# A transformer layer on eight cores: the order inside a pair of slots, and the order of the opening

## The chip, the cores and the metric

The kernel runs on the 8 cores of one Trainium2 chip, each with its own four of the 32 batches; nothing is exchanged between cores. A core has TensorE (PE: matrix products and transposes, results in one of eight PSUM banks), VectorE (DVE), ScalarE (ACT), GpSimd (POOL), SyncE (SP), and 16 DMA engines that serve all DMA queues. The engines run their own instruction streams and meet at semaphores. The metric is the device time of the slowest core in microseconds.

## The reference

One layer, x of shape (32, 256, 128):

```python
# attention: 16 heads of 8, relative positions clipped at 64
q, k, v = split_heads(layernorm(x) @ W_qkv + b_qkv)
pe_k, pe_v = rel_emb_k[dist], rel_emb_v[dist]        # dist = clip(j - i, -64, 64) + 64
attn = softmax(q/sqrt(8) @ k.T + einsum('bhqd,qkd->bhqk', q/sqrt(8), pe_k))
x = x + (attn @ v + einsum('bhqk,qkd->bhqd', attn, pe_v)) @ W_out + b_out
# 8 experts, the best 2 of them weighted by a softmax
y = layernorm(x)
w = top2_softmax(y @ gate)
x = x + sum_n w[..., n] * ((silu(y @ w0[n]) * (y @ w1[n])) @ wo[n])
```

## The kernel before

**Work and slots.** A core has 4 batches of 256 rows, that is 8 windows of 128 query rows. A *slot* is two heads of one window: 8 slots a window, 64 in all. The stream of every engine is a loop over pairs of slots (`for slot in range(0, SLOTS, 2)`), and each engine's order inside a pair is written out by hand. Half-slots (`hs`, two to a slot) place the work of whole batches: `PRE` and `POST` name the half-slot of each step relative to a batch's first slot, and `chain(hs)`, called at four points of a pair, issues what is due there.

**Attention of a slot.** TensorE computes scores into the banks SA and SB, and, six slots ahead (`LEAD`), the logits of the relative positions into RB and a second bank. VectorE (`take_logits`) and ScalarE copy these into `lrow`; SP stores them to `lscr` in DRAM (`store_logits`) and loads them shifted by one place a row into `bias` (`load_bias`). VectorE adds scores and bias and takes the row minimum (`head_logits`, L1010, two operations a slot), ScalarE takes the exponentials (L854), TensorE transposes them into the bank PT (`transposes`, L605), ScalarE copies PT to `pT` (`take_pT`, L869). Of the pair `slot`, `slot + 1` the transposes issued are those of `slot - 2` and `slot - 1`. There is one bank PT: each copy must be done before the next transposes, and before the next pair's logits.

**Once a window.** `value_products` (L622, 96 small products, bank GX) follow the last transposes of a window, at the end of the pairs 8, 16, 24, ... 64. In the following pair VectorE masks them (`own_rows`, L1021) and TensorE forms the context (`context`, L639 and L642, bank GX).

**Once a batch**, all through the bank LX: `CN_T`, `OUT_PROJ` (with VectorE's `residual`, `sums` and GpSimd's root), `NORM2`, then `XS`: TensorE transposes the normalised rows `xn2` into LX (L769), ScalarE copies them to `xs` (L910) and `xw_hi` (L914), GpSimd forms `xw_lo`. `GATE` (L776) multiplies `xs` by the gate. `STACK0` to `STACK3` prepare the next batch but one's heads.

**Experts.** 32 pairs of batch and expert, `j`, begin at slot 28, one hidden half a slot: `hidden(j, 0)` (6 products, bank H0) in the pair's first part, `hidden(j, 1)` (bank H1) in its second. ScalarE takes `tanh` (L876), VectorE `silu` (L1092) and `gated` (L1098). `output(j)` (L680, 8 products, in the bank GX, or LX in slots 2 of eight) follows a pair later, and VectorE's `add_expert` (L1110) adds it to the rows. The function `output_last` says in which pairs the output stands at the pair's end and not in its middle: in slots 4 and 6 of eight. The order in a pair on TensorE, with what belongs to the change:

```python
scores_and_logits(slot); stacks; hidden(j, 0); chain(2*slot)
transposes(slot - 2); chain(2*slot + 1)
output, unless output_last(slot)
hidden(j, 1); chain(2*slot + 2); fills; transposes(slot - 1); chain(2*slot + 3)
output, if output_last(slot); value_products; context
```

and on VectorE: `head_logits(slot)`, the late `add_expert` of the pair before, `own_rows`, `take_logits`, stacks, `head_logits(slot + 1)`, two `chain`s, the other `add_expert`, `silu`, `chain`, `gated`, `chain`. From slot 66 on only experts are left (the tail), with more banks and the output two pairs later.

**The opening.** SP loads the rows, `ek_win`, constants, writes `vscr`, four zero pads of `lscr` and then waits for `vscr` and loads 1 MB of value windows (L311, into `pT`'s late half). GpSimd fills `zeros`, `bias` (two fills, L370 and L371), forms the first batch's reciprocal deviations (`rstd_1(0)`), fills `val` (L428), and later forms `evt` (`value_rows`, L405). VectorE takes the statistics (`sums(0)`), forms `ek_s` (L1120), then `normalise(0)` (L968), then the rest of `ek` (L1124, L1127). TensorE bridges waits with products of zeros (`keep_busy`, L687): 9 ahead of the first transposes, 10 behind the first projection. Then come `qk_hi`, `qk_lo` (L1130), four stacks (L501, L502), the logits of six slots and the first pair's scores.

## Time and profile before

| | |
|---|---|
| time, median of 3 runs | 263.95 us (263.31 to 266.94) |
| profiled execution, its own time | 261.75 us |
| its span, slowest core | 259.2 us (cores: 254.3 to 259.2) |
| busy: TensorE, VectorE, ScalarE, GpSimd | 82%, 69%, 53%, 17% of the span |
| mean granted TensorE clock, all cores | 0.941 to 0.970 of full |
| chain that ended last | PE 59%, DMA 12%, DVE 9%, ACT 9%, issue 9% |

The page gives one execution on its slowest core, from the first to the last instruction; the execution's own time is 2.55 us longer than that span. A share of busy time is a mean over stages with different limits; a clock of 1.00 is 2.4 GHz, 0.50 is 1.2 GHz. "issue" is time in which an engine waited for nothing that the profile shows.

### The profile page before, as it was taken

To read this page: it belongs to the slowest core of one execution; us is meant where nothing else is said; L and a number is where in the kernel's file an instruction comes from. 1 tells how busy PE (TensorE), PEld (TensorE's weight loads), DVE (VectorE), ACT (ScalarE), POOL (GpSimd) and SP (SyncE) were. 2 spreads that over 40 slices of the span, in tenths; PEclk is the share of its full clock that TensorE was granted. 3 is DMA by queue.
4 is the path that set the end of the run, shared out by engine and by line. 5 is a ranking of instruction groups with operands and counts; after the bars stand their busy time and mean duration, and the time that the engine had idled before them with its cause. 6 is when DMAs were issued, how large, how long until landed. Compare 5 with 4: busy or idle time off the path is not lost.

```text
span 259.2 us, 7629 instructions; the slowest of 8 cores (254.3 to 259.2 us)
## 1 busy us (share of the span) xinstructions
PE 212.9 (82%) x2941; PEld 179.8 (69%) x2949; DVE 179.6 (69%) x599; ACT 138.4 (53%) x299; POOL 43.5 (17%) x60
## 2 busy tenths in 40 slices
PE   6661787896796898989878799889978998979994
PEld 1340554673674687788767797778868888979994
DVE  1561976636755579877967759686986677578984
ACT  1230679678557676766755547557744562232220
POOL 7141524222734110011101100000011000011000
PEclk9795599999999999999999799999997999999999
DMA  6957779879889737536663527746570000000000
GB/s 148 291 139 194 186 193 210 229 183 237 253 230 254 176 98 186 155 94 154 148 132 63 110 71 149 160 95 134 162 178 9 0 23 4 3 0 4 20 0 20
DMA packets 43699, 33.01 MB, mean 127 GB/s; under 512 B 1936, under 2 KB 43280, under 8 KB 43536
## 3 DMA queue, kind: packets, MB, share of 16 engines
q1 hardware_dynamic: 43232, 32.01, 49.9%
q10 hardware_dynamic: 432, 0.53, 0.9%
q8 instruction: 23, 0.38, 0.6%
q14 instruction: 12, 0.10, 0.1%
HBM read 18.38 MB, written 14.17 MB: 126 GB/s over the span
## 4 chain that ended last, share of the span: by engine, by line
PE 59%; DMA 12%; DVE 9%; ACT 9%; issue 9%; SPq 0%; DVEq 0%; ACTq 0%
PE pt_b L605 7%; DMA bias<-lscr 7%; PE gx_b L639 6%; PE h_b L665 5%; PE gx_b L680 4%; PE gx_b L622 4%; ACT prob L854 4%; PE h_b L667 4%; PE h_b L666 4%; DMA lscr<-lrow 3%; PE sa_b L554 3%; PE h_b L687 3%; PE rb_b L680 3%; PE gx_b L642 2%; ACT pT L869 2%
## 5 line engine op out<-in xcount | busy, mean ns | idle before, releaser
L854 ACT ACTIVATE prob<-sneg,nmax 128x256 f32<-128x256 f32 x128 | 57.7, 502 | 8.8 <-DVE nmax L1010 8.8
L869 ACT ACTIVATE pT<-pt_b 128x512 f32<-128x512 f32 x64 | 38.2, 596 | 38.7 <-PE pt_b L605 38.4
L1010 DVE CUSTOM_DVE_ANT_0 sneg<-sa_b,bias 128x256 f32<-128x256 f32 x64 | 24.5, 421 | 39.8 <-PE sa_b L554 28.8
L605 PE MATMUL pt_b<-small_sb,prob 128*128 128x128 f32 x256 | 41.4, 286 | 2.6 <-ACT pT L869 1.1
L605 PEld LDWEIGHTS pt_b<-small_sb,prob 128*128 128x128 f32 x256 | 30.1, 145 | 9.9 <-issue 7.7
L665 PE MATMUL h_b<-xw_hi,w_hi 128*128 128x256 f32 x104 | 33.9, 326 | 0.5 <-DVE ffn L1092 0.4
L667 PE MATMUL h_b<-xw_hi,w_lo 128*128 128x256 f32 x104 | 29.6, 285 | 0.0
L666 PE MATMUL h_b<-xw_lo,w_hi 128*128 128x256 f32 x104 | 29.5, 284 | 0.0
L554 PE MATMUL sa_b<-qk 32*128 32x256 f32 x64 | 16.6, 336 | 11.2 <-DVE nmax L1010 8.1
L1010 DVE CUSTOM_DVE_ANT_0 sneg<-sb_b,bias 128x256 f32<-128x256 f32 x64 | 24.3, 416 | 0.0
L639 PE MATMUL gx_b<-pT,val 128*32 128x128 f32 x512 | 21.7, 283 | 2.1 <-DVE mown L1021 2.1
L665 PEld LDWEIGHTS h_b<-xw_hi,w_hi 128*128 128x128 f32 x104 | 19.8, 190 | 3.3 <-DVE ffn L1092 1.2
L680 PE MATMUL gx_b<-wo_sb,ffn 128*128 128x128 f32 x160 | 21.5, 277 | 0.4 <-DVE resid L1110 0.4
L876 ACT ACTIVATE ffn<-h_b 128x512 f32<-128x512 f32 x26 | 15.3, 588 | 11.9 <-PE h_b L667 11.9
L1092 DVE SCALAR_TENSOR_TENSOR ffn<-ffn,h_b 128x512 f32<-128x512 f32 x26 | 17.7, 680 | 5.7 <-ACT ffn L876 5.5
L554 PEld LDWEIGHTS sa_b<-qk 32*128 32x128 f32 x64 | 9.8, 190 | 16.7 <-DVE nmax L1010 7.9
L680 PEld LDWEIGHTS gx_b<-wo_sb,ffn 128*128 128x128 f32 x160 | 19.4, 191 | 1.0 <-DVE resid L1110 0.9
L666 PEld LDWEIGHTS h_b<-xw_lo,w_hi 128*128 128x128 f32 x104 | 20.0, 192 | 0.0
L1021 DVE TENSOR_TENSOR mown<-gx_b,own 128x1024 f32<-128x1024 f32 x16 | 18.8, 1217 | 1.6 <-PE gx_b L622 1.6
L667 PEld LDWEIGHTS h_b<-xw_hi,w_lo 128*128 128x128 f32 x104 | 19.9, 191 | 0.0
L1098 DVE TENSOR_TENSOR ffn<-ffn,h_b 128x512 f32<-128x512 f32 x26 | 17.8, 686 | 0.8
L622 PE MATMUL gx_b<-pT,evt 128*32 128x64 f32 x768 | 12.4, 220 | 7.1 <-ACT pT L869 4.7
(160 smaller groups left out, 470.1 us busy)
## 6 DMA issues: line engine op xcount, KB each, us to landing
lscr<-lrow SPq DMA_DIRECT2D x32, 384.0 KB, 4.8
bias<-lscr SPq DMA_DIRECT2D x32, 384.0 KB, 5.8
lscr<-pT SPq DMA_DIRECT2D x4, 256.0 KB, 6.6
pT<-vscr SPq DMA_DIRECT2D x1, 1024.0 KB, 7.9
ffn<-w SPq DMA_DIRECT2D x4, 256.0 KB, 6.8
wo_sb<-w SPq DMA_DIRECT2D x4, 256.0 KB, 6.9
wo_sb<-wo SPq DMA_DIRECT2D x4, 256.0 KB, 5.7
resid<-x SPq DMA_DIRECT2D x4, 128.0 KB, 6.0
```

The lines of the kernel that those rows point to most:

```text
L554: return mm(SCORE[s % 2][:, S * i:S * i + S], qk[rows, b % 2, g, 0, P * c:P * c + P], qk[rows, b % 2, g, 1, :], start=True, stop=True)
L605: last = tr(PT[:, S * kc + P * i:S * kc + P * i + P], prob[:, s % 4, i, P * kc:P * kc + P], ident)
L622: last = mm(GX[32 * m:32 * m + 32, 64 * a:64 * a + 64], evt[:, c, at, :], pT[:, w % 2, kc, :, 4 * t:4 * t + 4], start=(k == 0), stop=(k == ...
L639: mm(GX[32 * m:32 * m + 32, P * g:P * g + P], val[:, b % 2, kc, 4 * g + m, :], pT[:, w % 2, kc, 4 * g + m, :], start=(kc == 0), stop=False)
L665: mm(o_m, w01_hi[:, i, e, cols], xw_hi[:, b % 2, :], start=True, stop=False)
L666: mm(o_m, w01_hi[:, i, e, cols], xw_lo[:, b % 2, :], start=False, stop=False)
L667: last = mm(o_m, w01_lo[:, i, e, cols], xw_hi[:, b % 2, :], start=False, stop=True)
L680: last = mm(OUTB[k][:, D * c:D * c + D], act_of[j % RING][:, S * m + P * c:S * m + P * c + P], wo_sb[:, e, m, :], start=(m == 0), stop=(m ...
L854: f(prob[:, s % 4, i, :], sneg[:, s % 2, i, :], ACT.Exp, bias=nmax[:, s % 2, i:i + 1], scale=-1.0).then_inc(s_exp, 1)
L869: f(pT[:, w % 2, :, h0:h0 + 5:4, :], PT[:, :].rearrange("p (c h q) -> p c h q", c=NC, h=2), ACT.Copy).then_inc(s_pt, 1)
L1010: V.tensor_tensor_reduce(out=sneg[:, s % 2, i, :], in0=SCORE[s % 2][:, S * i:S * i + S], in1=bias[:, q % 4, 2 * (s % 2) + i, col:col + S], ...
L1021: V.tensor_tensor(mown[:, 4 * half:4 * half + 4, :, :].rearrange("p a h (e q) -> p (a h) e q", e=4), GX[:, S * half:S * half + S].rearrang ...
```

## The change

In a pair, TensorE's `hidden(j, 1)` moves from ahead of `transposes(slot - 1)` to behind them. The output stands in the middle of every pair (`output_last` goes). VectorE's `gated` of a pair moves into the next pair, behind `head_logits(slot)`, and `add_expert` always runs in the pair of its output. `XS` is placed one half-slot earlier: ahead of `transposes(slot - 2)` on TensorE and of their copy on ScalarE. In the opening, `normalise(0)` moves ahead of `ek_sign` and `ek_s`; GpSimd fills `val` first, and `bias` only when the rows are normalised; the value load moves to ScalarE's queue, behind the copy of `sel`; the zero products behind the projection are 7, not 10; `take_logits` of slot 6 moves ahead of the first `head_logits`.

```diff
--- before.py
+++ after.py
@@ -45,7 +45,7 @@
 
 PRE = {"SUMS": (-16, 0), "NORM": (-14, 0), "ROWS_T": (-12, 0), "PROJECT": (-11, 0), "HI_LO": (-10, 0),
        "STACK0": (-8, 0), "STACK1": (-8, 0), "STACK2": (-6, 0), "STACK3": (-4, 0), "VALUES": (-9, 0)}
-POST = {"CX0": (14, 0), "CX1": (22, 0), "CN_T": (23, 1), "OUT_PROJ": (24, 1), "NORM2": (25, 1), "XS": (26, 1),
+POST = {"CX0": (14, 0), "CX1": (22, 0), "CN_T": (23, 1), "OUT_PROJ": (24, 1), "NORM2": (25, 1), "XS": (26, 0),
         "GATE": (27, 1), "GATE_SUM": (28, 0), "WEIGHTS": (28, 1)}
 EV_AT = 9
 CTX_AT = (11,11)
@@ -55,7 +55,7 @@
 WO_SLOT = 20
 CONST_SLOT = 2
 FFN_SLOT = 28
-BUSY = (9, 10)
+BUSY = (9,7)
 
 FILL = {s_: (0, 0, 4) for s_ in range(2, FFN_SLOT, 2)}
 
@@ -91,12 +91,6 @@
     if j >= J_TAIL:
         return 2 * (j % 2)
     return 1 if WO_SLOT_OF[j] % SL == (EV_AT + 1) % SL else 0
-
-
-def output_last(s):
-
-
-    return s < NS and s % SL not in ((EV_AT - 1) % SL, (CTX_AT[0] - 1) % SL)
 
 
 def heads_of(n):
@@ -307,8 +301,6 @@
 
             for k in range(4):
                 sp.dma_start(lscr[k, :, :, 0:P], zv).then_inc(s_lm[k // 2], 16)
-            sp.wait_ge(s_vscr, 48)
-            sp.dma_start(ev_raw, value_windows()).then_inc(s_evw, 16)
 
             def store_logits(q):
                 sp.wait_ge(s_ld, q + 1)
@@ -367,8 +359,7 @@
             gp_.memset(zeros_f, 0.0).then_inc(s_zero, 1)
             gp_.memset(mhalf[:, :], -0.5).then_inc(s_mh, 1)
             gp_.memset(rsel[:, HD:VS], 0.0).then_inc(s_rsel, 1)
-            gp_.memset(bias[:, :, :, 0:R], 0.0).then_inc(s_bz, 1)
-            gp_.memset(bias[:, :, :, R + WIN:BW], 0.0).then_inc(s_bz, 1)
+            gp_.memset(val[:, :, :, :, :], 0.0).then_inc(s_val0, 1)
 
             def rstd_1(b):
                 gp_.wait_ge(s_mv, b * 2 + 2)
@@ -425,7 +416,10 @@
 
             gp_.wait_ge(s_mh, 1)
             rstd_1(0)
-            gp_.memset(val[:, :, :, :, :], 0.0).then_inc(s_val0, 1)
+
+            gp_.wait_ge(s_xn, 2)
+            gp_.memset(bias[:, :, :, 0:R], 0.0).then_inc(s_bz, 1)
+            gp_.memset(bias[:, :, :, R + WIN:BW], 0.0).then_inc(s_bz, 1)
             gp_.wait_ge(s_evw, 16)
             gp_.wait_ge(s_small, 16)
             value_rows(0)
@@ -795,19 +789,15 @@
                 if slot == CONST_SLOT:
                     far_out()
                 chain(2 * slot + 1)
-                if not output_last(slot):
-                    for j in WO_AT.get(slot, []):
-                        output(j)
-                for h in HALVES.get(slot + 1, []):
-                    hidden(*divmod(h, 2))
+                for j in WO_AT.get(slot, []):
+                    output(j)
                 chain(2 * slot + 2)
                 keep_busy(fill[2], H0)
                 if 2 <= slot < NS + 2:
                     transposes(slot - 1)
+                for h in HALVES.get(slot + 1, []):
+                    hidden(*divmod(h, 2))
                 chain(2 * slot + 3)
-                if output_last(slot):
-                    for j in WO_AT.get(slot, []):
-                        output(j)
                 if slot + 1 in EV:
                     value_products(EV[slot + 1])
                 for part in CTX.get(slot + 1, []):
@@ -884,6 +874,8 @@
             take_xnT(0)
             act.wait_ge(s_sel, 16)
             f(sel[:, :, :].rearrange("p g m -> p (g m)"), sel_f, ACT.Copy).then_inc(s_selc, 1)
+            act.wait_ge(s_vscr, 48)
+            act.dma_start(ev_raw, value_windows()).then_inc(s_evw, 16)
             hi_parts(0)
             take_stack(0, 0, H0)
             take_logits(1, PT)
@@ -1112,6 +1104,7 @@
 
 
             sums(0)
+            normalise(0)
             dve.wait_ge(s_first, 16)
             dve.wait_ge(s_ekw, 16)
             V.tensor_tensor(ek_sign[:, :], mask[:, 0:1], mask[:, 1:2], ALU.subtract).then_inc(s_sign, 1)
@@ -1119,7 +1112,6 @@
             for c in range(NC):
                 V.tensor_scalar(ek_s[:, c, :], ek_w[:, c, :], ek_r[:, c:c + 1], ek_sign[:, 0:1], ALU.subtract,
                                 ALU.mult).then_inc(s_ekc, 1)
-            normalise(0)
             for c in range(NC):
                 V.tensor_scalar(ek_w[:, c, :], ek_w[:, c, :], ek_r[:, c:c + 1], mask[:, 1:2], ALU.subtract,
                                 ALU.mult).then_inc(s_ekc, 1)
@@ -1166,15 +1158,17 @@
                     sums(SUMS[hs])
 
             for slot in range(0, SLOTS, 2):
+                if slot == 0:
+
+                    take_logits(LEAD)
                 if slot < NS:
                     head_logits(slot)
-                if output_last(slot - 2):
-                    for j in WO_AT.get(slot - 2, []):
-                        add_expert(j)
+                for h in HALVES.get(slot - 1, []):
+                    gated(h // 2)
                 if slot - 1 in EV:
                     own_rows(EV[slot - 1], 0)
                     own_rows(EV[slot - 1], 1)
-                if slot + LEAD < NS:
+                if 0 < slot < NS - LEAD:
                     take_logits(slot + LEAD)
                 for b, g in STACK.get(2 * slot, []):
                     if g % 2 == 1:
@@ -1187,14 +1181,11 @@
                     V.tensor_tensor(bout_far[:, :, :], LX[:, 0:NC * D].rearrange("p (c d) -> p c d", c=NC),
                                     bout_sb.unsqueeze(1).to_broadcast([P, NC, D]), ALU.add).then_inc(s_bout, 1)
                 chain(2 * slot + 1)
-                if not output_last(slot):
-                    for j in WO_AT.get(slot, []):
-                        add_expert(j)
+                for j in WO_AT.get(slot, []):
+                    add_expert(j)
                 for h in HALVES.get(slot, []):
                     silu(h // 2)
                 chain(2 * slot + 2)
-                for h in HALVES.get(slot + 1, []):
-                    gated(h // 2)
                 chain(2 * slot + 3)
```

## Rows read from the trace of the kernel before

**Rows 1.** Windows view: us, each engine's busy time (x instructions), granted clock, DMA share, GB/s.

```profile
131.00:157.00 26.00, 21.42 (x338) 19.48 (x338) 18.74 (x67) 14.16 (x33) 1.65 (x3) 0.93 0.43 92
```

**Rows 2.** Waits, all stretches: us in total, times, longest.

```profile
PE lx_b L680 <- ACT xs L910: 4.0, 2, 2.0
...
PE gx_b L622 <- ACT pT L869: 4.7, 6, 0.8
...
DVE sneg L1010 <- DMA bias<-lscr: 10.9, 4, 5.5
```

**Rows 3.** Windows view, two stretches of the opening.

```profile
9.00:10.00 1.00, 0.67 (x2) 0.61 (x3) 0.38 (x1) 0.71 (x2) 0.00 (x0) 0.54 1.20 321
...
15.00:16.00 1.00, 0.25 (x8) 0.28 (x9) 0.61 (x1) 0.45 (x1) 0.00 (x0) 1.00 0.24 90
```

**Rows 4.** Opening in order of time: start us, us; in brackets idle before, releaser.

```profile
1.73 0.95 POOL L370 MEMSET bias<- 128x1024 f32 x1
...
5.50 1.81 POOL L428 MEMSET val<- 128x2048 f32 x1
...
7.62 0.59 DVE L968 TENSOR_SCALAR xn<-resid,mv,rstd 128x128 f32<-128x128 f32 x2
...
8.82 0.56 DVE L1127 TENSOR_TENSOR ek<-mown,ek_s 128x384 fp32r<-128x384 f32 x1
...
11.17 2.98 PE L687 MATMUL pt_b<-zeros_sb 128*128 128x512 bf16 x10
...
12.99 0.69 DVE L1130 TENSOR_TENSOR qk_lo<-qk,qk_hi 128x512 fp32r<-128x512 f32 x1 [0.70 <-ACT qk_hi L835]
...
14.09 0.40 PE L501 MATMUL h_b<-qk_hi,sel 32*128 32x256 f32 x2
```

**Rows 5.** One line's instructions in the opening: ns min/median/max, first and last start.

```profile
L1120 DVE TENSOR_SCALAR ek_s<-mown,small_sb,ek_sign x2: 364/630/896, 6.5 to 7.3; 128x192 fp32r<-128x192 f32 x2
```

**Rows 6.** Chain that ended last, after the opening: start us, us, what.

```profile
20.33 4.84 DMA bias<-lscr
...
26.10 0.47 DVE lrow L998
```

**Rows 7.** Groups of instructions: busy us, mean ns, idle before.

```profile
L1010 DVE CUSTOM_DVE_ANT_0 sneg<-sa_b,bias 128x256 f32<-128x256 f32 x64 | 24.5, 421 | 39.8 <-PE sa_b L554 28.8
...
L1098 DVE TENSOR_TENSOR ffn<-ffn,h_b 128x512 f32<-128x512 f32 x26 | 17.8, 686 | 0.8
```

**Rows 8.** Slots 52 and 53, in order of time, and the next pair's first score.

```profile
178.64 0.59 ACT L876 ACTIVATE ffn<-h_b 128x512 f32<-128x512 f32 x1
...
179.11 0.60 ACT L869 ACTIVATE pT<-pt_b 128x512 f32<-128x512 f32 x1
...
179.85 0.35 PE L554 MATMUL sa_b<-qk 32*128 32x256 f32 x1 [0.24 <-ACT pT L869]
```

**Rows 9.** Slots 32 and 33, TensorE in order of time.

```profile
111.01 1.55 PE L622 MATMUL gx_b<-pT,evt 128*32 128x64 f32 x96 [0.78 <-ACT pT L869]
```

**Rows 10.** Slots 40 and 41, TensorE in order of time.

```profile
132.87 0.35 PE L513 MATMUL lx_b<-qk_hi,sel 32*128 32x256 f32 x1 [1.43 <-issue]
```

**Rows 11.** The pair of slots 42 and 43, in order of time.

```profile
140.93 2.35 DVE L1021 TENSOR_TENSOR mown<-gx_b,own 128x1024 f32<-128x1024 f32 x2
...
143.83 0.38 ACT L910 ACTIVATE xs<-lx_b 128x256 f32<-128x256 f32 x1
...
144.26 1.16 PE L680 MATMUL lx_b<-wo_sb,ffn 128*128 128x128 f32 x8 [2.02 <-ACT xs L910]
...
147.09 0.86 PE L776 MATMUL lx_b<-small_sb,xs 128*128 128x8 f32 x4
```

**Rows 12.** Windows view, the stretch behind that wait.

```profile
146.00:150.00 4.00, 4.00 (x71) 3.90 (x73) 2.38 (x12) 1.39 (x3) 0.00 (x0) 0.62 0.64 117
```

**Rows 13.** The pair of slots 26 and 27, TensorE in order of time.

```profile
92.27 0.60 PE L605 MATMUL pt_b<-small_sb,prob 128*128 128x128 f32 x4
```

**Rows 14.** The tail, VectorE in order of time.

```profile
231.57 0.60 DVE L1056 TENSOR_SCALAR cn<-resid,mv,rstd 128x128 f32<-128x128 f32 x2
```


## The prediction

> **What bounds the kernel now.** I read the views in this order: granted clock and busy times by stage, the waits, the chain that ended last, then single pairs of slots in order of time. From 96 to 232 us TensorE is the path: it is busy over 80% of that time, and what it loses are short stretches in which it waits for a copy. The stretch 131 to 157 us is the worst, with 0.93 as its granted clock [rows 1]. The waits name the two kinds that matter: twice the output product waits 2.0 us for ScalarE's copy `xs`, and six times the value products wait 0.8 us for the last copy of `pT` [rows 2]; the same two lines, with the same times, stand in the trace of each of the eight cores. Ahead of 60 us the path is latency: loads of `bias` end four waits of VectorE, 10.9 us in all [rows 2], the longest of them, 5.5 us, at the end of the opening. So a gain can come from three places: an earlier first logit, those waits of TensorE, and the clock that falls behind one of them.
>
> All sums are made against the profiled execution: 261.75 us, of which 259.2 are span. The median of the runs shown is 263.95, 2.2 us more, and the forecast is carried over to it by the difference.
>
> **The opening.** Now `normalise(0)` starts at 7.62, behind `ek_s`, though its reciprocal deviations are ready at 5.55. Ahead of `ek_sign` it starts at 5.6 and ends at 6.2. Transposes, copy and projection follow at once and end at about 8.4, as TensorE is then idle for 1.0 us only, and gaps of 1.0 to 1.4 us elsewhere left the granted clock at 1.00; now the gap is 3.0 us and the projection runs with the clock at 0.54 to 0.50 [rows 3]. But `take_qk` stands behind the four `ek` operations on VectorE. GpSimd's two `bias` fills of 0.95 us [rows 4] now start when the rows are normalised, at 6.25, just ahead of those. What a fill does to them is seen today: `val`'s fill ends at 7.31 [rows 4], and the first `ek_s`, started at 6.52, took 896 ns and the second 364 [rows 5]; the first ended when the fill had ended. So I add them one behind the other: 6.25 + 1.90 of fills + 4 x 0.33 = 9.5, and `ek`'s 0.56 [rows 4] make 10.05. With no collision it would be 9.1. The Trainium skill's page SBUF — State Buffer, section Who interferes with whom, says that such a VectorE operation and a GpSimd one block each other fully, whichever starts first; the 896 ns agree. By that rule the moved fills buy nothing from the `ek` chain, and the sum stands; did they only share the port, 0.5 us more would be gained.
>
> From `take_qk` on the steps are today's: it starts with the projection's end, at 11.42, and `qk_lo` ends 2.3 us later, at 13.68 [rows 4]. Started at 10.05, `qk_lo` ends at 12.35, and the stacks start at 12.4, not 14.09 [rows 4], where today the ten zero products (11.17 to 14.15 [rows 4]) end just before. Seven of them from 8.4 are over by 10 to 11.4, so their removal alone is worth nothing: ten would also be over by then at the full clock. Gain 1.7, between 1.0 and 2.7. Against it: TensorE idles 1 to 2.5 us ahead of the stacks, and may do stacks and logits at half clock. They are about 1.3 us of the path; I charge 0.3, bounds 0 and 1.0.
>
> The value load costs its issue, 0.33 us, on ScalarE's queue instead of SP's. ScalarE waits there for `vscr`, which landed at about 8.55, and its next task, `hi_parts`, is due at 11: cover 2 us. Behind it on ScalarE all copies wait, so without that cover each microsecond would be lost. In the DMA engines nothing is won: they are full until 14 (share 1.20 at 9 us) and nearly empty at 15 (0.24) [rows 3]. The first logits would be stored from about 15.2, with data moving a microsecond later, so I charge nothing; the bound is 1.0. GpSimd's first `value_rows` then still starts at about 16.6, which nobody awaits before the ninth slot.
>
> `take_logits(6)` now runs while VectorE waits for `bias` (which lands at 25.2 [rows 6]). Today its 0.47 us stand on the chain between the first two heads [rows 6]: gain 0.47. Everything behind the opening is issued by slot, so the gain is handed on. **Opening: 1.7 - 0.3 + 0.5 = 1.9, bounds 0.5 and 3.2.**
>
> **The pairs, 28 to 63.** `gated` (0.69 us [rows 7]) moves behind the two halves of `head_logits(slot)` (0.42 each with overlap, 0.69 together [rows 7]). On VectorE `own_rows`, `take_logits`, the second `head_logits` and `add_expert` are queued behind it; TensorE's output product waits for it. Measured from a pair's first score, `gated` is over at 0.54 + 0.69 + 0.69 = 1.9 and TensorE reaches the output product after scores 0.5, hidden half 0.75 and transposes 0.45, at 1.7: a new wait of 0.2 to 0.3 in each of 18 pairs, if nothing hides it.
>
> *Plain pairs* (slots 4 and 6 of eight, where the output was last). ScalarE's chain hides it: copy, two exponentials, `tanh` (178.64), the second copy of `pT` (179.11 to 179.7), then the next scores at 179.85, released by that copy [rows 8]. TensorE had been done 0.2 us before. None of these is moved, so ten pairs gain and lose nothing; without the cover they would cost 10 x 0.3.
>
> *Value products* (slots 32, 40, 48, 56, 64). Now transposes are followed directly by them, with 0.78 us of waiting [rows 9]. The second hidden half, 6 products spaced 0.117 us = 0.70, moves in between, and the transposes come 0.70 earlier. The copy of `pT` is then limited by `tanh`, 0.7 us earlier than now. Gain 0.72 each; 2.9 for the four without 40, bounds 1.5 and 3.1.
>
> *Slots 38 to 41*. The two stacks at 132.87 waited 1.43 us [rows 10], for `add_expert` to free the bank that the late output of slot 38 had filled. That output is now earlier in slot 38 and its `add_expert` in the same pair. With 0.6 from VectorE's earlier start in slot 38, about 1.0 at the stacks and 0.6 at the value products: gain 2.2, bounds 1.0 and 2.6.
>
> *`own_rows` pairs* (slots 34, 50). It comes 0.69 later, and the context products reach it at 4.3 instead of 3.9 us after the pair's start: loss 0.3 in slot 34, nothing in 50, where they were later anyway. Bounds 0.8 and 0.
>
> *XS*, batches 1 and 2. At slot 42 `xs` is copied at 143.83, behind a `pT` copy, two exponentials and a `tanh`, and the output starts at 144.26 after 2.02 us of waiting [rows 11]. Behind that the granted clock is at half (1.2 GHz) until 149.0: 0.62 from 146 to 150 [rows 12]. Ahead of `transposes(40)`, TensorE transposes at 141.4 (once the stack is copied), `xs` is there at 142.25, the output starts at 142.4. What is late next: the gate product shares the bank LX with the output and waits for `add_expert`, which VectorE reaches after `gated` 0.69, `own_rows` 2.35 [rows 11], a copy 0.47, `head_logits` 0.69 and its own 0.6: 140.93 + 4.8 = 145.7. The gate starts at 145.75, not 147.09 [rows 11]: 1.35. TensorE idles there for 1.25 us, within the gaps that kept the clock, so the gate and context products save another 0.95 of half clock. Gain 2.3; slot 58 by the same steps 2.2. Together 4.5, bounds 1.5 and 6.5.
>
> *XS, batch 0* (slot 26): no output waits. But the transposes of `xn2` must await the stack's copy (91.1), and now `transposes(24)` stand behind them, then ScalarE's `xs` and `xw_hi` ahead of `pT`. The second transposes start at 92.9 instead of 92.27 [rows 13]: loss 0.65, bounds 0.2 and 1.0.
>
> **The tail.** `normalise_2` of batch 3 no longer stands behind `gated`; it starts at 231.0 instead of 231.57 [rows 14], and TensorE waited for it: 0.6. Otherwise VectorE's and TensorE's order there is the same.
>
> **Sum**: 1.9 + 2.9 + 2.2 - 0.3 + 4.5 - 0.65 + 0.6 = 11.15. 261.75 - 11.15 = 250.6; 263.95 - 11.15 = 252.8.
>
> **Rivals.** (a) *The clock stays low in the XS pairs*: the wait only changes place, from `xs` to the gate's bank, and 1.25 + 0.3 us of idling still bring the half clock. For it: 2.0 us did. Against: 1.43 at 132 us did not. It leaves 1.5 of 4.5: 255.8. (b) *The opening gives nothing*, as the first stores meet the value load in the DMA engines or the half clock comes sooner: 252.8 + 1.9 = 254.7; both together 257.7. (c) *The change does not do what it says in the pairs*: ScalarE's chain binds the value pairs too, the moved half hides nothing, and slot 40 finds its bank as late as now: 252.8 + 2.9 + 2.2 = 257.9. (d) *Slower*: VectorE becomes the path. If it starts each pair 0.6 us late, as after `gated` today, the output waits 0.9, not 0.3. Unhidden, 18 x 0.9 = 16.2 us turn the gain into a loss: 269. It decides from 11.15/18 = 0.62 us a pair. Against it: `gated` leaves exactly the place that makes VectorE late, and ScalarE's chain hides 0.6 in ten pairs.
>
> **How the numbers follow.** Forecast 0.56 (252.8, own range 250 to 256), (a) 0.15, (b) 0.12, (c) 0.11, (d) 0.06. The range 249 to 259 holds all but (d) and the ends of the bounds. A measurement of this kernel can tell about 2% from no change: faster means below 258.7. That holds in nine tenths of the forecast, (a) and (b) and in half of (c): 0.9 x 0.83 + 0.05 = 0.80 faster, 0.06 slower, 0.14 the same.
>
> **What would show it.** Stacks at about 12.4 us, first head logits at 23 to 24; no wait of the output product for `xs`, a new one of the gate product for `add_expert`; granted clock 1.00 from 131 to 200; value products 0.2 us behind the hidden half; stacks of slot 40 without a wait; scores of the plain pairs still released by the copy of `pT`. It would be wrong if output products waited for `gated` with the next scores released by them, or if the clock fell in the pairs.

## The result, and the profile after

The changed kernel takes **259.98 us** (median of 16 runs, 257.6 to 261.4), beside 264.02 us for the kernel before (16 runs). The ratio is 0.985, 95% interval [0.982, 0.987]: 1.5% faster, 4.0 us, where 4.2% and 11.2 us were forecast. The forecast of 252.8 and its range of 249 to 259 both missed. In some executions of any kernel the cores of one half of the chip are slower; all ratios leave those out, and where too few others are left, no ratio is given.

Unless a core is named, the views after are of the slowest core, whose span is 258.2 us. Waits of the whole run (us in total, times, longest):

```profile
PEld pt_b L599 <- issue: 9.4, 15, 2.8
...
DVE sneg L1002 <- DMA bias<-lscr: 6.4, 3, 3.2
DVE stat L948 <- DMA resid<-x: 5.5, 2, 3.7
PEld h_b L659 <- DVE ffn L1084: 3.2, 4, 1.3
...
PEld lx_b L770 <- DVE resid L1102: 2.3, 2, 1.2
...
PE gx_b L616 <- ACT pT L859: 0.8, 1, 0.8
...
PEld lx_b L674 <- ACT xs L902: 0.5, 2, 0.3
```

Against [rows 2], the two waits that the change was to remove are gone: the value products wait once for `pT`, not six times, and the output product waits 0.2 to 0.3 us for `xs`, not 2.0. The gate product (L770) waits for `add_expert` in their place, as foretold. Two lines were not foretold: TensorE's transposes wait up to 2.8 us for "issue", which is nothing that the profile shows (1.1 us at most before), and its hidden products (L659) wait up to 1.3 us for `silu` (L1084; 0.6 before).

The first of these is the pair of slot 34, in order of time (start, us, engine, line, what, times; in brackets the idle time before and its releaser):

```profile
112.00 0.42 DVE L1002 CUSTOM_DVE_ANT_0 sneg<-sa_b,bias 128x256 f32<-128x256 f32 x1 [1.62 <-PE sa_b L548]
112.10 0.49 ACT L836 ACTIVATE lrow<-pt_b 128x384 f32<-128x384 f32 x1 [1.46 <-PE pt_b L541]
...
112.59 0.28 PE L661 MATMUL h_b<-xw_hi,w_lo 128*128 128x256 f32 x1
...
115.47 0.71 PEld L599 LDWEIGHTS pt_b<-small_sb,prob 128*128 128x128 f32 x4 [2.80 <-issue]
115.50 1.09 PE L599 MATMUL pt_b<-small_sb,prob 128*128 128x128 f32 x4 [2.63 <-issue]
```

The transposes need the exponentials and the `pT` copy of the pair ahead, done before 112, and the copy at 112.10, done at 112.6. They start at 115.5. The same gap of TensorE's products stands in the same place on all eight cores, 1.5 to 2.9 us long. On this core the clock fell behind it: 112 to 122 us has 0.66 granted.

```profile
112.00:122.00 10.00, 7.37 (x72) 6.90 (x76) 6.50 (x17) 3.76 (x8) 0.73 (x1) 0.66 0.45 104
```

The DMA view of half a microsecond in that gap (queue, kind, packets, MB, share of the 16 engines) holds one packet that carries instructions (it starts at 113.0); from 107 to 113 this queue moved none:

```profile
q8 instruction: 1, 0.02, 11.3%
```

The page counts 23 such packets, 0.38 MB, in the run. TensorE executes 2 x 2946 weight loads and products: some 256 instructions to a packet.

```profile
q8 instruction: 23, 0.38, 0.6%
```

The other places that answer to rows of before. The opening [rows 3 to 5], then the first heads [rows 6]:

```profile
5.69 0.60 DVE L960 TENSOR_SCALAR xn<-resid,mv,rstd 128x128 f32<-128x128 f32 x2 [1.23 <-POOL rstd L370]
...
6.35 0.95 POOL L421 MEMSET bias<- 128x1024 f32 x1 [0.70 <-DVE xn L960]
6.40 2.02 DVE L1113 TENSOR_SCALAR ek_s<-mown,small_sb,ek_sign 128x192 fp32r<-128x192 f32 x2
...
7.41 1.10 PE L485 MATMUL gx_b<-xnT,wqkv_sb 128*128 128x256 f32 x4 [0.56 <-ACT xnT L817]
...
9.03 0.56 DVE L1119 TENSOR_TENSOR ek<-mown,ek_s 128x384 fp32r<-128x384 f32 x1
...
11.90 0.51 PE L495 MATMUL h_b<-qk_hi,sel 32*128 32x256 f32 x2 [1.88 <-DVE qk_lo L1122]
...
19.09 1.14 SPq L321 DMA_DIRECT2D bias<-lscr  x2
...
20.89 0.61 SPq L328 DMA_DIRECT2D resid<-x  x1
...
23.11 0.42 DVE L1002 CUSTOM_DVE_ANT_0 sneg<-sa_b,bias 128x256 f32<-128x256 f32 x1 [3.24 <-DMA bias<-lscr]
...
26.42 0.49 DVE L948 BATCH_NORM_STATS2 stat<-resid 128x6 f32<-128x128 f32 x2 [1.83 <-DMA resid<-x]
27.10 0.41 DVE L1002 CUSTOM_DVE_ANT_0 sneg<-sa_b,bias 128x256 f32<-128x256 f32 x1
```

Both `ek_s` last as long as the fills beside them, 2.02 us for two; the stacks start at 11.9, where 12.4 was forecast; the first head is at 23.1. But the second pair's head, at 27.1, stands on VectorE behind statistics that wait 1.83 us for batch 1's `x`, a load whose place on SP's queue the change left alone.

The pair of slot 42 [rows 11, 12], and the first hidden half of slot 46:

```profile
143.64 0.38 ACT L902 ACTIVATE xs<-lx_b 128x256 f32<-128x256 f32 x1 [0.53 <-PE lx_b L763]
144.07 0.97 PEld L674 LDWEIGHTS lx_b<-wo_sb,ffn 128*128 128x128 f32 x8 [0.21 <-ACT xs L902]
...
147.39 0.61 PE L770 MATMUL lx_b<-small_sb,xs 128*128 128x8 f32 x4 [0.95 <-DVE resid L1102]
```

```profile
157.58 0.60 DVE L1102 SCALAR_TENSOR_TENSOR resid<-gx_b,wf,resid 128x128 f32<-128x128 f32 x2
158.09 0.68 DVE L1084 SCALAR_TENSOR_TENSOR ffn<-ffn,h_b 128x512 f32<-128x512 f32 x1
158.82 0.19 PEld L659 LDWEIGHTS h_b<-xw_hi,w_hi 128*128 128x128 f32 x1 [1.34 <-DVE ffn L1084]
```

The `xs` pair works as foretold, and its granted clock is 1.00 (141.5 to 150.7 us). In the pair of slot 44, which also has the gate's weights, VectorE now has `gated` and `add_expert` ahead of `silu`; `silu` comes at 158.1, two microseconds behind its `tanh`, and the next first hidden half waits 1.1 us for its bank; on this core the granted clock then falls, 0.70 from 157 to 162.

**Pair by pair.** The time from one pair's first score on TensorE to the next pair's, as the median of the eight cores:

| pair of slot | before | after | forecast of the difference | after, 84 products more (below) |
|---|---|---|---|---|
| 26 (XS, batch 0) | 6.60 | 7.27 | +0.65 | 7.36 |
| 32, 48, 56 (value products) | 6.67 each | 5.92, 5.93, 6.23 | -0.72 each | 5.93, 5.92, 6.23 |
| 34, 50 (`own_rows`) | 6.63, 6.91 | **8.92**, 7.35 | +0.3, 0 | 7.03, 7.04 |
| 38 and 40 | 15.35 | 12.63 | -2.2 | 12.64 |
| 42, 58 (XS) | 11.44, 10.21 | 9.20, 8.73 | -2.3, -2.2 | 9.20, 8.74 |
| 44, 46 | 4.81, 4.94 | **6.20, 6.03** | 0, 0 | 4.82, 6.05 |
| 62, first score to the end | 52.61 | 51.87 | -0.6 | 51.91 |

### The profile page after: what moved, and what is told of

Read it like the earlier page. It is cut to its first block, busy times and chain, and to the rows that moved or that the text cites. A ratio compares the mean times of both kernels' runs of the same rounds, so it can differ in the third digit from the quotient of the medians.

```text
span 258.2 us, 7631 instructions; the slowest of 8 cores (252.5 to 258.2 us)
## 1 busy us (share of the span) xinstructions
PE 215.9 (84%) x2946; PEld 182.3 (71%) x2946; DVE 179.9 (70%) x599; ACT 137.8 (53%) x299; POOL 43.6 (17%) x60
## 4 chain that ended last, share of the span: by engine, by line
PE 54%; DVE 17%; issue 10%; DMA 9%; ACT 8%; POOL 1%; SPq 0%; DVEq 0%; ACTq 0%; POOLq 0%
PE gx_b L633 6%; DMA bias<-lscr 6%; PE pt_b L599 6%; PE gx_b L674 4%; PE gx_b L616 4%; ACT prob L844 4%; PE h_b L659 4%; PE sa_b L548 3%; DVE sneg L1002 3%; PE h_b L661 3%; PE h_b L660 3%; PE gx_b L636 3%; DVE mown L1013 3%; PE rb_b L674 3%; DVE ffn L1090 2%
## 5 line engine op out<-in xcount | busy, mean ns | idle before, releaser
L599 PEld LDWEIGHTS pt_b<-small_sb,prob 128*128 128x128 f32 x256 | 30.3, 146 | 11.5 <-issue 9.4
L659 PE MATMUL h_b<-xw_hi,w_hi 128*128 128x256 f32 x104 | 34.1, 328 | 2.4 <-DVE ffn L1084 2.4
L548 PE MATMUL sa_b<-qk 32*128 32x256 f32 x64 | 16.5, 335 | 10.4 <-DVE nmax L1002 6.2
L659 PEld LDWEIGHTS h_b<-xw_hi,w_hi 128*128 128x128 f32 x104 | 20.1, 193 | 5.3 <-DVE ffn L1084 3.2
L866 ACT ACTIVATE ffn<-h_b 128x512 f32<-128x512 f32 x26 | 15.3, 587 | 10.4 <-PE h_b L661 10.4
L990 DVE COPY lrow<-rb_b 128x384 f32<-128x384 f32 x31 | 17.1, 551 | 2.4 <-PE rb_b L541 1.5
L1084 DVE SCALAR_TENSOR_TENSOR ffn<-ffn,h_b 128x512 f32<-128x512 f32 x26 | 17.7, 680 | 1.5 <-ACT ffn L866 1.4
L633 PEld LDWEIGHTS gx_b<-pT,val 128*32 128x32 f32 x512 | 15.6, 111 | 3.7 <-DVE mown L1013 2.8
```

The source lines that it names most:

```text
L548: return mm(SCORE[s % 2][:, S * i:S * i + S], qk[rows, b % 2, g, 0, P * c:P * c + P], qk[rows, b % 2, g, 1, :], start=True, stop=True)
L599: last = tr(PT[:, S * kc + P * i:S * kc + P * i + P], prob[:, s % 4, i, P * kc:P * kc + P], ident)
L633: mm(GX[32 * m:32 * m + 32, P * g:P * g + P], val[:, b % 2, kc, 4 * g + m, :], pT[:, w % 2, kc, 4 * g + m, :], start=(kc == 0), stop=False)
L659: mm(o_m, w01_hi[:, i, e, cols], xw_hi[:, b % 2, :], start=True, stop=False)
L1084: V.scalar_tensor_tensor(act_of[j % RING], act_of[j % RING], 1.0, HB[expert_bank(j, 0)][:, :], ALU.add, ALU.mult).then_inc(s_ag, 1)
```

## The experiments

The theory after this reading: TensorE's instructions come by DMA, 256 at a time, one block ahead; where a block holds the 96 value products (192 instructions in 1.5 us) it is used up before the next has landed. The rival: a wait for data that the records don't name. All ratios are to the kernel before, run on the same chip beside it, with 95% intervals; times are medians of all runs.

**Shifting the blocks.** Narrow zero products at the end of the first pair, where TensorE waits for the first head, move all later instructions against the blocks' ends:

```
+if slot == 0:
+    for _ in range(64):         # 128 and 84 in the runs behind
+        mm(H0[0:32, 0:64], zeros[:, 0:32], zeros[:, 0:64], start=True, stop=True)
 keep_busy(fill[2], H0)
```

> The changed kernel with 64 narrow zero products more (128 instructions: 64 weight loads and 64 products of 64 columns) at the end of the first pair of slots, where TensorE waits 5 to 7 us for the first head. They compute nothing that is used and only move everything behind them by half a block of 256 instructions. Theory 1 (TensorE's instructions arrive in blocks of 256 by DMA, and a block that is used up in 4.4 us, with the 96 value products in it, is empty before the next one has landed): the stall of 1.5 to 2.9 us ahead of the transposes in the pair of slot 34 goes on all eight cores, that pair takes 6.4 to 6.9 us instead of 8.9, the gaps in the middle of the scores of slot 44 go too, and the kernel takes 256 to 257.5 us instead of 260.0. Theory 2 (a wait for data that the records don't name, brought in by the new order of a pair): the stall stays where it is, pair 34 takes 8.9 us, the kernel 259.5 to 260.5.

Measured with 64: 264.15 us, ratio 1.005 [0.999, 1.012]. Pair 34 takes 7.0 us and pair 44 4.8 on all eight cores, as the first theory said; the time, foretold at 256 to 257.5, does not follow. Pair 10 takes 9.1 to 12.7 us instead of 6.5, and pair 58 11.0 to 12.6 on seven cores instead of 8.7, with such gaps in the midst of the scores, where TensorE waits for no semaphore at all. Slot 10, in the core with the longest span:

```profile
45.07 0.38 PE L548 MATMUL sb_b<-qk 32*128 32x256 f32 x1
49.99 0.18 PEld L548 LDWEIGHTS sa_b<-qk 32*128 32x128 f32 x1 [4.74 <-issue]
```

These two are the scores of one pair, issued one behind the other; 4.5 us lie between them, and the instruction packet started between 47.0 and 47.5. No wait for data can stand there.

> As the kernel before it, but 128 narrow zero products (256 instructions, one whole block), so that the ends of the blocks fall where they fell in the changed kernel. Theory 1 (instructions in blocks of 256): the stall of the pair of slot 34 is back on most cores, the pair takes 8 to 9 us, the kernel 259 to 261. Theory 2 (a wait for data): the same as without the products, 259.5 to 260.5. Theory 3 (more work ahead of the first head only keeps the clock up, and that is what the 64 products brought, if they brought something): 128 bring as much or more, 257 or less, and pair 34 stays short.

Measured with 128, a whole block: 263.2 us, but the four runs lie between 259.9 and 264.2, and there is no ratio: the time says nothing here. The pairs do. The stall of pair 34 is back, 8.7 us in the median of the cores, with 7.0 on two of them and 11.5 to 11.9 on two; so is that of pair 44 (5.7 to 10.4). The place follows the count of instructions modulo 256 (on six cores of eight), so theory 1 stands, and theory 3, that more zero products help by themselves, falls. Its slot 6 starts 1.5 us later than in the changed kernel (37.4 against 35.9), in which the 128 products themselves can have a part.

In the changed kernel a block's packet mostly moves in the midst of the block ahead of it. In the pair of slot 34 it starts later, on all eight cores 2.7 to 4.1 us behind the end of a bias load's issue, when that load's 384 KB have mostly passed; the stall ends 2.4 to 2.8 us behind the start of the packet. From such numbers a shift of 168 instructions was worked out as one that leaves no stall.

> The changed kernel with 84 narrow zero products (168 instructions) at the end of the first pair, instead of 64. Theory 1, as the two shifts before it left it: a block of 256 instructions is asked for in the midst of the block ahead of it, its packet waits until a bias load that is moving has passed (some 3.2 us behind that load's issue), and can be used 2.4 us later; a stall is what is left when the block ahead has been used up by then. Worked out with these numbers over the times of the changed kernel, a shift of 168 leaves none: pair 34 6.4 to 7.0 us (8.9), pair 44 4.8 (6.2), pair 10 6.4 to 6.6 and pair 58 8.7 (9.1 and 11.3 with 64 products); the kernel 255.5 to 257.5. Rival: any shift only moves the stall to another pair, as 64 products did, and 84 give 260 to 264.

Measured: **255.09 us, ratio 0.962 [0.954, 0.971]**, and once more 254.18, 0.963 [0.959, 0.967]. Pairs 34 and 44 take 7.03 and 4.82, pairs 10 and 58 6.44 and 8.74. The pair of slot 34 without its stall:

```profile
115.75 0.28 PE L661 MATMUL h_b<-xw_hi,w_lo 128*128 128x256 f32 x1
115.85 0.42 PEld L599 LDWEIGHTS pt_b<-small_sb,prob 128*128 128x128 f32 x4
```

So 168 instructions that compute nothing make the kernel some 5 us faster. Is that a gift to any kernel?

> The kernel before the change with the same 84 narrow zero products at the end of the first pair. If the late instructions are the new order's own trouble (before, 0.75 us of waiting and the second hidden half gave the block time to land): nothing to win, 263.5 to 265, with pair 34 6.6 us and pair 44 4.8 us as they are. Rival: the narrow products help by themselves, at the first heads or by the clock: 3 us or more are won here too, 261 or less.

Measured: 263.99 us, ratio 1.001 [0.996, 1.006]. Nothing: before the change, pairs 34 and 44 had no such stall, with or without the products.

**Why the block is late.** One wait more on SP's queue, with all of TensorE's instructions in place, holds back the bias load that slot 32 issues:

```
 def load_bias(q): ...
+    if q == 18:
+        sp.wait_ge(s_ttr, 2 * 34 + 1)
```

> The changed kernel with one wait more on SP's queue: the bias load that slot 32 issues (at 109.1 us in the profile, landed some 4.5 us later, read by VectorE only at 121) waits for the first half of slot 34's head (113.0). TensorE's instructions are the same and stand where they stood. If the packet of instructions waits behind that load: it moves at 110 to 111 and not at 112.3, the stall ahead of the transposes of slot 34 goes on most cores, the pair takes 7.0 to 7.3 us instead of 8.9, and the kernel 257 to 258.5. Rival: the block is used up too fast whatever moves; the stall stays at 1.5 us or more and the pair at 8.4 or more.

Measured: 258.49 us, ratio 0.977 [0.970, 0.984]. The bias load is issued at 115.09 on the core shown, the packet started between 114.0 and 114.5, ahead of it, and the stall is shorter but there:

```profile
115.09 0.36 SPq L323 DMA_DIRECT2D bias<-lscr  x1
115.15 0.28 PE L663 MATMUL h_b<-xw_hi,w_lo 128*128 128x256 f32 x1
116.94 0.42 PEld L601 LDWEIGHTS pt_b<-small_sb,prob 128*128 128x128 f32 x4 [1.71 <-issue]
```

Over the cores it is 0 to 2.1 us, not 1.5 to 2.9; the pair takes 7.97 us instead of 8.92. The load accounts for about 1 us of the 1.9 by which the stalled pair exceeds 7.0. The rest is there without it: the packet starts earlier, but still late, and what holds it then is not shown.

**The parts of the change.** The pairs alone, and the opening alone (the diff's lines of the one or the other taken back):

> The new order of the pairs (and of XS) with the opening of before. If the two parts of the change add up: the opening is worth 1.0 us by slot 24, so 260.5 to 261.5; the pair of slot 34 stalls as in the changed kernel (8 to 9 us), pair 42 takes 9.2, the pairs with value products 5.9, pair 26 7.3. Rival: the stalls belong to the earlier start that the new opening gives, pair 34 takes 6.6 and the kernel 257 to 258.

Measured: 259.21 us, ratio 0.979 [0.970, 0.987]. That is no worse than the whole change, though the opening is not in it, and it was not foretold: pair 34 takes 7.04 us on all eight cores and does not stall; pair 44 takes 6.5. With the opening of before, ten zero products come back for seven, and every block ends six instructions earlier in the program. Where the packet for pair 34 stands beside the bias load of slot 32 (the load's issue; the packet in a window of 0.5 us), in the slowest core of the kernel before (window from 108.0), the changed kernel (from 113.0) and this one (from 110.5):

```profile
108.97 0.80 SPq L329 DMA_DIRECT2D bias<-lscr  x1
q8 instruction: 1, 0.02, 14.8%
```

```profile
108.56 0.56 SPq L321 DMA_DIRECT2D bias<-lscr  x1
q8 instruction: 1, 0.02, 11.3%
```

```profile
111.13 1.16 SPq L323 DMA_DIRECT2D bias<-lscr  x1
q8 instruction: 1, 0.02, 13.4%
```

Counted from slot 32's first score, the packet starts at 2.4 to 3.3 us in the eight cores before, at 2.1 to 2.7 here, and at 6.3 to 7.8 in the changed kernel; the load is issued at 3.0 to 3.2 in all three. So the stall is not the price of the wait for `pT` that the change removed, since that wait is gone here too. It needs the new order and the new opening together, as the new opening with the order of before (next run) does not stall there either. Of the opening, the six instructions are what reaches so far: with the blocks' ends in one place (the two runs behind that) both openings give the same pairs from slot 28 on. With the bias load held back the packet starts at 4.5 to 6.3; why six instructions move it by 2 us and more even then is not shown.

> The new opening with the order of the pairs of before. If the opening is worth 1.0 us by slot 24 and nothing behind that slot changes: 262.5 to 263.5, pair 34 6.6, pair 42 10 to 11.4. As predicted for the opening (1.9): 262.0. Rival: it gives nothing, since the second pair waits for batch 1's x: 263.5 to 264.5, with slots 4 to 6 taking 1 us more than before.

Measured: 262.1 us, ratio 0.989 [0.980, 0.997]; 3.0 us less than before, by the interval between 1 and 5. To set the two openings side by side with the blocks' ends in one place:

> The new order of the pairs with the opening of before, and 81 narrow zero products (162 instructions, with the 6 that the opening of before has more 168, as with 84 in the changed kernel). The pairs from slot 28 on take the same times as with 84 products in the changed kernel. If the new opening is worth the 1.9 us predicted: 2 us longer than that kernel. If only what is left by slot 24: 1 us longer. Rival: bias loads in slots 0 to 20 take it all back: the same within 0.5 us.

> The changed kernel with 84 narrow zero products once more, in the same job as the kernel before this one, to set the two openings side by side: 254.5 to 255.5.

Measured: the old opening 262.41 us, 0.988 [0.982, 0.995]; the new one 254.18, 0.963 [0.959, 0.967]. The median of the cores' spans over the runs that the ratios use is 252.1 against 250.0: 2.1 us, near the 1.9 of the forecast. But cores that stalled are in the first number; in the two profiles the median spans are 251.1 and 250.0, 1.0 us apart, of 1.8 at the first score of slot 0. So the new opening is worth 1 to 2 us at the end, and these runs do not decide between the two. The rest of the 8 us between the times is in the slowest cores. In the old opening's profile that is one core (260.0, the others 249.4 to 252.9), on which a block ended in the midst of the value products of slot 8:

```profile
47.49 1.33 PE L616 MATMUL gx_b<-pT,evt 128*32 128x64 f32 x81 [0.73 <-issue]
52.39 0.65 PE L616 MATMUL gx_b<-pT,evt 128*32 128x64 f32 x15 [3.57 <-issue]
```

```profile
52.00:60.00 8.00, 7.61 (x91) 5.72 (x93) 4.19 (x11) 3.87 (x8) 1.88 (x2) 0.57 0.19 52
```

A stall of 3.6 us, and behind it the half clock for most of 8 us. On the other seven cores this block's packet starts between 39.9 and 44.5 us, on this one at 50.0. A place that is safe on most cores is not so on all: the cores' times differ (in the changed kernel slot 28 starts between 94.7 and 98.5 us). In the other five runs of this kernel three to five cores take over 255 us.

**The new wait for `silu`, and XS of batch 0** (the edit, shortened).

```
+late = slot in (44, 60)
+if late: silu of HALVES[slot]          # ahead of add_expert
 for j in WO_AT.get(slot, []): add_expert(j)
-for h in HALVES.get(slot, []): silu(h // 2)
+if not late: silu of HALVES[slot]
+XS = {h + (b == 0): b for h, b in XS.items()}
```

> The changed kernel with two things put back or turned round: in the pairs of slots 44 and 60 VectorE does silu ahead of add_expert, and the step XS of batch 0 alone stands in its old place, behind the first half of slot 26. If silu's late start is what the first hidden halves of slots 46 and 62 wait for, the waits of 1.1 and 0.7 us there go and the pair of slot 46 takes 4.9 to 5.2 us instead of 6.0, that of slot 62 0.3 to 0.6 less; the pair of slot 26 takes 6.6 us instead of 7.3, as before the change. Together 1.5 to 2.3 us: 257.7 to 258.5. The rival: the pairs behind 44 are held by late instructions and not by silu, the time comes back as another stall there, and only the 0.65 us of slot 26 are won: 259.3.

Measured: 258.28 us, ratio 0.977 [0.971, 0.984], against 0.985 [0.982, 0.987] for the change as it was. Pair 26 takes 6.61, as before the change. Pair 46 takes 5.53 us and not 6.03; the remaining 0.6 us are still a wait for `silu`, which now stands behind `gated` and the gate's weights alone:

```profile
159.88 0.68 DVE L1085 SCALAR_TENSOR_TENSOR ffn<-ffn,h_b 128x512 f32<-128x512 f32 x1
160.47 0.60 DVE L1103 SCALAR_TENSOR_TENSOR resid<-gx_b,wf,resid 128x128 f32<-128x128 f32 x2
160.61 0.19 PEld L660 LDWEIGHTS h_b<-xw_hi,w_hi 128*128 128x128 f32 x1 [0.82 <-DVE ffn L1085]
```

The waits of 0.7 and 0.6 us behind slot 62 are gone, and from its first score to the end it takes 51.36 us, not 51.87. Pair 34 stalled longer here and takes 10.5 us, which took 1.6 of it back.

**Batch 1's x.**

```
 store_logits(1)
+sp.dma_start(resid[:, 1, :, :], x_v[1]).then_inc(s_x[1], 16)
 load_bias(0)
 load_bias(1)
 store_logits(2)
-sp.dma_start(resid[:, 1, :, :], x_v[1]).then_inc(s_x[1], 16)
```

> The changed kernel with the load of batch 1's x issued ahead of the first bias load on SP's queue (while SP waits for the first store to land) instead of behind the third store. Theory 1 (the opening's gain of 1.4 us at the first head is lost again because VectorE waits up to 1.8 us for this load between its first heads): the statistics of batch 1 no longer wait, slots 0 to 6 take 0.5 to 1.5 us less, the kernel 258.5 to 259.5. Rival: the load takes DMA time from the first store and bias load, or the second bias load binds the second pair anyway; the first head is up to 0.5 us later and the kernel the same, 259.7 to 260.5.

Measured: 260.19 us, ratio 0.985 [0.975, 0.995]: the same. The load was what slot 4 waited for: its pair takes 4.6 us on all eight cores, where it was 4.6 to 7.1. The time from slot 0 to 2 is 1.0 longer, and pair 34 took 12.0 us on one core. The slowest core gains nothing; the median core's span in the profile is 253.0 us, against 254.7 in the changed kernel.

**Together.**

> The shift by 84 products, silu ahead of add_expert in slots 44 and 60, XS of batch 0 in its old place, and the early load of batch 1's x, all in the changed kernel. If the four are independent: the shift's 2.5 to 3.5 us, 2 from silu and XS, 0.5 to 1 from the load: 253 to 255.5, which is near what was predicted for the change itself. Rival: the earlier times of the pairs bring the blocks' ends and the bias loads together again and a stall of 1 to 3 us comes back in some pair: 256 to 258.

Measured: 254.9 us, no ratio. The four runs lie between 250.3 and 268.7, so it is not known whether this is better than the shift alone. The shift in its place puts a block's end in slot 26 once XS of batch 0 is put back, where a gap of 0.5 to 0.8 us on six cores, 1.1 and 1.9 on two, stands in the midst of the second transposes. Also, the pair of slot 24 takes 8.4 to 9.7 us instead of 7.3 on some cores of nearly every kernel, before and after. Where it takes 9.0, gaps of 1.5 and 1.1 us come first, and the granted clock is 0.81 over the pair. The next run moves zero products into the first of these gaps; it has the 84 products as well:

```
+if slot == 22:
+    keep_busy(fill[2], H0)
 chain(2 * slot + 2)
+if slot != 22:
     keep_busy(fill[2], H0)
```

> The shift by 84 products alone, with the four wide zero products of slot 22 done ahead of the values' products instead of behind them, so that they stand in the 1.5 us in which TensorE waits for the normalised context. If the pair of slot 24 takes 8.6 to 9.0 us instead of 7.3 on some cores because the granted clock fell behind that gap and the next one: 7.3 on all eight cores, the same number of instructions, and 253.5 to 255 instead of 255.1. Rival: the falls come from elsewhere; three or four cores still take 8.6 or more there and the time is that of the shift, 255.

Measured: 254.64 us, 0.967 [0.960, 0.975], the same as the shift. Pairs 22 and 24 are 0.6 and 0.3 us shorter, but two cores of eight still took 8.5 in pair 24, behind gaps of 0.6 and 0.8 us.

> The changed kernel with 80 narrow products (160 instructions), the zero products of slot 22 in the gap, silu ahead of add_expert in slots 44 and 60, and XS of batch 0 in its old place. With 84 products and XS in its old place the block's end came into the second transposes of slot 26 and cost 0.8 us; 8 instructions fewer should take it away. Pair 26 6.6 to 6.7 us, pair 34 7.0, pair 44 4.8, pair 46 5.5, and 252.5 to 254. Rival: a block's end so near to the value products of slot 8 stalls pair 8 or 10 by 2 to 3 us: 255 to 257.

Measured: 254.7 us, 0.965 [0.960, 0.971]: not better; three cores took 10.5 in pair 24.

> The kernel before this one, with the early load of batch 1's x as well. If that load is worth the 1.1 us that it gave by slot 6: 251.5 to 253. Rival: what is won by slot 6 is waited for again in slots 8 to 24, where heads wait for bias loads: the same as without it.

Measured: **252.69 us, ratio 0.958 [0.953, 0.963]**, below the change as it was by more than both intervals, and of the versions tried the one to keep. Pair 34 takes 7.03, 44 4.81, 46 5.53, 4 4.63. It differs from the version ahead of it by the early load alone and takes 2 us less, though the two intervals overlap, [0.953, 0.963] and [0.960, 0.971]. What the load has to do with it is not shown: in the profiles the median core starts slot 6 at 36.1 us with it and 35.9 without, slot 18 at 63.6 and 63.8, and is 2.2 us ahead only at slot 24.

## Why the prediction was wrong

**The term that failed** is the slot 34 part of the `own_rows` pairs, "loss 0.3 in slot 34", together with the zero that the other pairs got ("ten pairs gain and lose nothing"). Slot 34 lost 2.3 us, 44 1.4 and 46 1.1. In 34 and 44 that was TensorE's own supply of instructions: where the blocks' ends were moved by 168 instructions, 34 lost 0.40 (the 0.3 of the forecast) and 44 nothing, and the kernel took 254.2 to 255.1, 9.8 to 10.0 us less than before by the ratios, where 11.2 were forecast. So some 5 of the missing 7 us were this one cause. The prediction asked "What is late next" of ScalarE and VectorE, and never of TensorE's own instructions. One of its signs of being wrong, that the clock falls in the pairs, came true behind this stall: pair 34 has 0.72, 0.83 and 0.85 granted on three cores of eight.

The Trainium skill's page Runtime: NRT & Kernel Launch, section Instruction fetch mechanics, says that instructions come in 16 KiB blocks of 256, fetched by a DMA queue of the sequencer's own while the current block runs, and that crossing a block is mostly hidden. The traces agree on the blocks (23 packets, 0.38 MB), and on "mostly": in the pairs from slot 28 on, all eight cores stall at two crossings only. But these two are not hidden: they cost 1.5 to 2.9 us in pair 34 and 0.8 to 1.7 in pair 44, and a crossing cost 3.6 and 4.5 us on single cores of two other kernels.

**Pair 46** lost its 1.1 us to rival (d) in small: VectorE late with `silu`, as `gated` and `add_expert` stand ahead of it. The forecast weighed this for the output product, which never waited long, and not for `silu`, whose next reader is the first hidden half of the pair behind. It costs that only in the pair with the gate's weights on VectorE; silu first took back 0.5 of it.

**What held.** The value pairs gained 0.75, 0.74 and 0.44 us (0.72 forecast); slots 38 to 41 2.7 (2.2); `xs` in slot 42 2.2 (2.3), with the gate's wait for `add_expert` in its place and the clock at 1.00 (in the three cores whose clock had not fallen there before, it gained 0.7, not the 1.35 that the forecast put on the wait, so more of the 2.2 is clock than it said); XS of batch 0 lost 0.67 (0.65); the tail gained 0.7 (0.6). Slot 58 gained 1.5 and not 2.2: before, it took 9.4 us on four cores and 11.0 on four, where the clock fell, and the one profile priced the dearer case for all.

**The opening** gave 1.4 us at the first head, and 2.1 in the median core's span where the blocks' ends are in one place, or 1.0 by the two profiles (1.9 forecast). The sum of its steps was 0.5 too long, since the fills lay beside `ek_s` and not one behind the other with it. The sentence that failed is "Everything behind the opening is issued by slot, so the gain is handed on": in the changed kernel batch 1's `x` is waited for in slot 2, and the median core was ahead by 1.9 us at slot 2, and by 0.9 at slot 18. "Their removal alone is worth nothing", of the three zero products, was also wrong: they are six instructions, and with the opening of before, which has them, pair 34 did not stall.

**Left open.** The bias load's share of a late block is known for one pair only (about one half), what holds the packet back for the other half is not, and how a single such step as the early load of `x` changes the later stalls was not followed. What makes the clock of slot 24 fall on some cores and not on others was not found.

## What to carry to other kernels

A new order on TensorE, or a few instructions more or fewer far ahead of it, also changes when its next instructions arrive: look at the instruction packets of the DMA view, and where a gap says "issue" and all inputs are done, count instructions, not semaphores. A few narrow products in an idle place then shift the ends of the blocks; here that gave 5 us or cost 4. So compare two orders of a kernel at several such shifts before one of them is called better.

## What the runs showed that was not expected

- TensorE's instructions move in packets of some 256; on all eight cores the stalled block of pair 34 was used 2.4 to 2.8 us behind the start of its packet.
- Adding 168 or 128 instructions in an idle place gave 255.1 and 264.2 us, against 260.0 with none.
- The chip's time is its slowest core's: in one profile a stall of 3.6 us and the half clock behind it made one core of eight 7 us longer than any other.
- The stall of 2.6 us in slot 34 was followed by a granted clock of 0.66 over 10 us. On four other cores it was 1.5 to 1.8 us and pair 34 took 8.4 to 8.7, 1.3 to 1.6 more than without; on a fifth, also with 1.8, it took 10.1.
